# A two-layer transformer block on one core: the first layer's mixture of experts computed on each token's four experts alone, on rows sorted by expert through device memory

**Profile.** One profiled execution on the slowest core, in us unless ns is written; L12 is line 12 of the kernel. 1 busy time (PEld: TensorE's weight loads), 2 busy tenths in 40 slices (PEclk: granted clock), 3 DMA queues, 4 the chain that ended last, 5 costly groups with the idle time before them and its releaser, 6 DMA issues.

```text
span 975.0 us, 17461 instructions
## 1 busy us (share of the span) xinstructions
PE 890.4 (91%) x5653; PEld 778.2 (80%) x5668; DVE 739.2 (76%) x1649; ACT 436.0 (45%) x929; POOL 258.9 (27%) x219
## 2 busy tenths in 40 slices
PE   4889899989998999899899989999998699888888
PEld 2678798879887988888798879888888677887877
DVE  4668858885888588778958885887688688777765
ACT  2345425552654356345525552654345254233331
POOL 6222403140314123223404140313110201243532
PEclk9989899989998999999999989999998989999999
DMA  4140130013101210320130012101300200113131
GB/s 148 39 88 11 66 55 32 11 65 54 43 0 65 54 43 13 81 57 11 64 54 32 11 65 54 43 0 42 77 2 1 78 11 1 45 45 89 44 89 44
DMA packets 25881, 44.49 MB, mean 46 GB/s; under 512 B 2912, under 2 KB 19696, under 8 KB 24832
## 3 DMA queue, kind: packets, MB, share of 16 engines
q1 hardware_dynamic: 19712, 23.20, 10.5%
q0 software_dynamic: 6144, 20.98, 6.3%
HBM read 32.63 MB, written 1.05 MB: 35 GB/s over the span
## 4 chain that ended last, share of the span: by engine, by line
PE 44%; issue 24%; DVE 18%; ACT 6%; POOL 4%; DMA 2%; DVEq 1%; ACTq 1%; SPq 0%; POOLq 0%
PE stage L877 11%; PE stage L879 10%; PE stage L878 10%; DVE pg L1484 3%; DVE ff L1502 3%; POOL edwl L559 3%; DVE sm L1458 2%; DVE pTl L1471 2%; PE ps_s L1073 2%; PE ps_o L878 2%; ACT ff L664 2%; ACT pr L644 2%; PE ps_o L879 1%; PE ps_t L1015 1%; PE ps_o L877 1%
## 5 line engine op out<-in xcount | busy, mean ns | idle before, releaser
L644 ACT ACTIVATE pr<-sm,nm 128x208 f32<-128x208 f32 x128 | 59.7, 466 | 192.6 <-DVE nm L1458 192.4
L877 PE MATMUL stage<-xTh,guwh 128*128 128x512 f32 x256 | 104.6, 409 | 3.7 <-DVE acc L1536 3.7
L500 POOL TENSOR_TENSOR guwl<-gu_raw,guwh 128x512 fp32r<-128x512 f32 x32 | 41.7, 1316 | 242.4 <-ACT guwh L585 242.3
L879 PE MATMUL stage<-xTh,guwl 128*128 128x512 f32 x256 | 101.6, 397 | 0.0
L878 PE MATMUL stage<-xTl,guwh 128*128 128x512 f32 x256 | 101.0, 395 | 0.0
L1536 DVE SCALAR_TENSOR_TENSOR acc<-stage,scores,acc 128x256 f32<-128x256 f32 x128 | 53.1, 477 | 39.6 <-PE stage L879 39.6
L514 POOL TENSOR_TENSOR hhl<-ff,hhh 128x1024 fp32r<-128x1024 f32 x16 | 38.3, 2391 | 162.7 <-ACT hhh L674 162.7
L1015 PE MATMUL ps_t<-ident,pr 128*128 128x128 f32 x256 | 50.8, 280 | 26.1 <-DVE pTl L1471 25.3
L877 PE MATMUL stage<-dnwh,hhh 128*128 128x256 f32 x256 | 74.2, 290 | 0.3
L1015 PEld LDWEIGHTS ps_t<-ident,pr 128*128 128x128 f32 x256 | 33.6, 142 | 50.5 <-DVE pTl L1471 34.1
L878 PE MATMUL stage<-dnwl,hhh 128*128 128x256 f32 x256 | 72.5, 283 | 0.0
(11 more groups left out here) (403 smaller groups left out, 3052.7 us busy)
## 6 DMA issues: line engine op xcount, KB each, us to landing
gu_raw<-in_L_ffn_gate_up_proj POOLq DMA_DIRECT2D x16, 512.0 KB, 3.7
dn_raw<-in_L_ffn_down_proj POOLq DMA_DIRECT2D x16, 256.0 KB, 3.7
vbh<-vph SPq DMA_DIRECT2D x8, 512.0 KB, 4.6
vbl<-vpl SPq DMA_DIRECT2D x8, 512.0 KB, 7.6
eg_raw<-in_L_ffn_w_gate SPq DMA_DIRECT2D x16, 176.0 KB
eg_raw<-in_L_ffn_w_up SPq DMA_DIRECT2D x16, 176.0 KB
ed_raw<-in_L_ffn_w_down SPq DMA_DIRECT2D x16, 176.0 KB
qkv_raw<-in_L_attn_Wq POOLq DMA_DIRECT2D x8, 256.0 KB, 2.9
```

Of the source, the lines that this page charges most:

```text
L500: nc.gpsimd.tensor_tensor(piece[1], piece[2], piece[0].bitcast(F32), ALU.subtract).then_inc(w_lo, 1)
L644: nc.scalar.activation(pr[:, n % 2, 0:KW], sm[:, n % 2, :], ACT.Exp, bias=nm[:, n % 2:n % 2 + 1], scale=-1.0, accum_out=rs[:, n % 2:n % 2 ...
L877: nc.tensor.matmul(out_, a[0], b[0], start=start, stop=False, skip_group_check=True)
L879: return nc.tensor.matmul(out_, a[1], b[0], start=False, stop=stop, skip_group_check=True)
```

**Starting point.**

| | before |
|---|---|
| time, median of 3 (us) | 970.09 (969.04, 970.09, 975.14) |
| span of the profiled execution (us) | 975.0 |
| PE matmul busy | 890.4 us (91%) |
| VectorE busy | 739.2 us (76%) |
| ScalarE busy | 436.0 us (45%) |
| GpSimd busy | 258.9 us (27%) |
| chain that ended last | PE 44%, issue 24%, DVE 18%, ACT 6%, POOL 4% |
| read from device memory | 32.63 MB |
| first layer's loop, from its first global scores to the last addition of the output projection | 48.15 to 771.6 us |

**Computes.**

```python
def _L0_ffn_ref(hidden_states, router_weight, router_bias, gate_up_proj, gate_up_proj_bias, down_proj, down_proj_bias):
    ALPHA, LIMIT, TOP_K = 1.702, 7.0, 4          # E, D = 16, 256
    x = hidden_states.reshape(-1, hdim)          # 1024 x 256
    logits = x @ router_weight.T + router_bias
    top_val, top_idx = jax.lax.top_k(logits, TOP_K)
    top_val = jax.nn.softmax(top_val, axis=-1)
    router_scores = jnp.zeros_like(logits).at[jnp.arange(T)[:, None], top_idx].set(top_val)
    gate_up = jnp.einsum('th,ehd->etd', x, gate_up_proj) + gate_up_proj_bias[:, None, :]
    gate, up = gate_up[..., ::2], gate_up[..., 1::2]
    gate, up = jnp.minimum(gate, LIMIT), jnp.clip(up, -LIMIT, LIMIT)
    glu = gate * jax.nn.sigmoid(gate * ALPHA)
    out = jnp.einsum('etd,edh->eth', (up + 1.0) * glu, down_proj) + down_proj_bias[:, None, :]
    return (out * router_scores.T[:, :, None]).sum(axis=0)

x = x + attn0(layernorm(x)) + ffn0(layernorm(x))   # first layer
x = x + attn1(layernorm(x)) + ffn1(layernorm(x))   # second layer: recurrence and another mixture
```

**Change tried.** The router's choice is turned into a row number for each of the 4096 (token, expert) entries: each expert's entries begin at a multiple of 256 rows, and 31 tiles of 256 rows hold them all, whatever the choice. GpSimd scatters the normalised rows of the tokens, by 32 indirect DMAs of 128 rows, into a zeroed buffer `xs` of 7936 rows in device memory (8.1 MB, zeroed by eight DMAs). Each tile loads its rows and, by a register, its expert's weights; it transposes the rows, computes gate, up and down products for 256 rows, and stores its result in `ys`. At the end of the layer 32 indirect DMAs gather each token's four results, and VectorE adds them by their weights. Before, an expert's 1024 columns took 96 matmuls: 48 of 512 columns and 48 of 256. A tile takes 36 of 256 columns and 4 transposes. The tiles are placed in a pipeline, five to a pair of heads (two in each head's steps and one between the pairs), from the end of the first pair until the middle of the last. The loops over the pairs are unrolled on all engines, and the bias of the down projection comes as a further term of the first pair's output projection.

```diff
+TK = 256
+NTILES = (T * TOPK - EXPERTS) // TK + EXPERTS
+ROWS = NTILES * TK
+TJ = 32
...
+def place(p, b):
+    return 5 * (p - 1) - 2 + b
...
+def units():
+    out = []
+    def add(u, n, by):
+        out.append(((u, n), by))
+    def ffn(q):
+        if tile(q) or tile(q + 3):
+            add("xd", q, ("d" if tile(q + 3) else "") + ("a" if tile(q) else ""))
+        if tile(q + 2):
+            add("f", q + 2, "da")
+    def heads_qk(h):
+        add("q", h, "d")
+        add("k", h, "d")
+    heads_qk(0)
+    for v in range(4):
+        add(f"v{v}", 0, "d")
+    for p in range(PAIRS):
+        for j in range(2):
+            add("sg", 2 * p + j, "a")
+            ffn(place(p, 2 * j))
+            ffn(place(p, 2 * j + 1))
+            if 2 * p + j + 1 < HEADS:
+                heads_qk(2 * p + j + 1)
+        if p + 1 < PAIRS:
+            for v in range(4):
+                add(f"v{v}", p + 1, "d")
+        ffn(place(p, 4))
+        add("wo0", p, "d")
+        add("wo1", p, "d")
+    return out
...
+        ff = s0("ff", [P, 3, T])
+        hh = [s0(f"hh{n}", [P, 2, TK], F32R) for n in "hl"]
+        xrow = s0("xrow", [P, 2, TK // P, H])
+        xgT0 = [s0(f"xgT0{n}", [P, 2, KC, TK], F32R) for n in "hl"]
...
+        xs = nc.dram_tensor("xs", (ROWS, H), F32).ap()
+        ys = nc.dram_tensor("ys", (ROWS, H), F32).ap()
...
+            sp.wait_ge(zeroed, 1)
+            per = ROWS // P * H // 8
+            for n in range(8):
+                sp.dma_start(xs.rearrange("(p r) h -> p (r h)", p=P)[:, n * per:(n + 1) * per],
+                             oT[0][:].rearrange("p j t -> p (j t)")[:, 0:per].bitcast(F32)).then_inc(xs_zeroed, 16)
...
+            def load_rows(n):
+                sp.dma_start(xrow[:, n % 2, :, :], xs[n * TK:(n + 1) * TK, :].rearrange("(t p) h -> p t h", p=P))\
+                    .then_inc(xg_loaded[n % 2], 16)
+            def load_gu(n):
+                e = sp.value_load(eid_i[0:1, n:n + 1], min_val=0, max_val=EXPERTS - 1)
+                sp.dma_start(gu_raw[:], gup[bass.ds(e, 1)].rearrange("a (k p) n -> p (a k) n", p=P)).then_inc(gu_loaded, 16)
...
+            def ffn(q):
+                if tile(q + 5) and q + 5 >= 2:
+                    sp.wait_ge(x_full, q + 4)
+                    load_rows(q + 5)
+                if tile(q):
+                    sp.wait_ge(stage_read_act, seen(("xd", q), "a"))
+                    sp.dma_start(ys[q * TK:(q + 1) * TK, :].rearrange("(t p) h -> p t h", p=P), yo[:, q % 2, :, :])\
+                        .then_inc(y_stored[q % 2], 16)
+                if tile(q + 4) and q + 4 >= 1:
+                    sp.wait_ge(gu_lo, 2 * (q + 4))
+                    load_gu(q + 4)
+                if tile(q + 3) and q + 3 >= 1:
+                    sp.wait_ge(dn_lo, q + 3)
+                    load_dn(q + 3)
+            def load_qkv(p):
+                sp.wait_ge(wq_lo, 3 * p)
+                for n, w in enumerate((wq, wk, wv)):
+                    sp.dma_start(qkv_raw[:, n, :, :], w.rearrange("(k p) (g n) -> g p k n", p=P, n=2 * HD)[p])\
+                        .then_inc(wq_loaded, 16)
+            load_qkv(1)
+            values_copies(0)
+            sp.wait_ge(tiles_known, 1)
+            load_gu(0)
+            load_dn(0)
+            sp.wait_ge(ebias_full, 1)
+            sp.wait_ge(xs_full, TOPK * NT * 16)
+            load_rows(0)
+            load_rows(1)
+            for p in range(PAIRS):
+                if p:
+                    values_copies(p)
+                    ffn(place(p - 1, 4))
+                ffn(place(p, 0))
+                ffn(place(p, 1))
+                if p + 1 < PAIRS:
+                    sp.wait_ge(wo_lo, p + 1)
+                    sp.dma_start(wo_raw[:], wo.rearrange("(g j d) n -> g d j n", j=2, d=HD)[p + 1]).then_inc(wo_loaded, 16)
+                ffn(place(p, 2))
+                if p + 2 < PAIRS:
+                    load_qkv(p + 2)
+                ffn(place(p, 3))
...
+            qkv_lows(0)
+            pool.wait_ge(rows_known, 1)
+            pool.wait_ge(xs_zeroed, 8 * 16)
+            for t in range(NT):
+                for k in range(TOPK):
+                    pool.indirect_dma_start(out=xs, out_offset=bass.IndirectOffsetOnAxis(ap=row_of[:, k, t:t + 1], axis=0),
+                                            in_=xn[:, t, :], in_offset=None).then_inc(xs_full, 16)
+            for p in range(PAIRS):
+                ffn(place(p, 0))
+                ffn(place(p, 1))
+                pool.wait_ge(wo_hi, p + 1)
+                nc.gpsimd.tensor_tensor(wo_piece[1], wo_piece[2], wo_piece[0].bitcast(F32), ALU.subtract)\
+                    .then_inc(wo_lo, 1)
+                ffn(place(p, 2))
+                if p + 1 < PAIRS:
+                    qkv_lows(p + 1)
+                ffn(place(p, 3))
+                ffn(place(p, 4))
+            pool.wait_ge(y_stored[0], 16 * ((NTILES + 1) // 2))
+            pool.wait_ge(y_stored[1], 16 * (NTILES // 2))
+            for t in range(NT):
+                if t >= 4:
+                    pool.wait_ge(combined, t - 3)
+                for k in range(TOPK):
+                    pool.indirect_dma_start(out=comb[t % 4][:, k, :], out_offset=None, in_=ys,
+                                            in_offset=bass.IndirectOffsetOnAxis(ap=row_of[:, k, t:t + 1], axis=0))\
+                        .then_inc(gathered[t % 4], 16)
...
+            def rows_transposed0(n):
+                if tile(n):
+                    stage_free("xd", n - 3)
+                    pe.wait_ge(xg_loaded[n % 2], 16 * (n // 2 + 1))
+                    for k in range(KC):
+                        for t in range(TK // P):
+                            ins = nc.tensor.transpose(x_part(n - 3)[:, k * TK + t * P:k * TK + (t + 1) * P],
+                                                      xrow[:, n % 2, t, k * P:(k + 1) * P], ident[:])
+                    ins.then_inc(x_full, 1)
+            def first_product(n, piece):
+                if tile(n):
+                    g, c = piece // 2, piece % 2
+                    if piece == 0:
+                        stage_free("f", n)
+                        pe.wait_ge(stage_read_dve, seen(("xd", n - 3), "d"))
+                        pe.wait_ge(gu_lo, 2 * (n + 1))
+                    o = stage_of("f", n)[:, g * 512 + c * TK:g * 512 + (c + 1) * TK]
+                    for k in range(KC):
+                        ins = three(o, [guw[m][:, n % 2, k, g, c * P:(c + 1) * P] for m in range(2)],
+                                    [xgT0[m][:, n % 2, k, :] for m in range(2)], k == 0, k == KC - 1)
+                    ins.then_inc(f_full, 1)
+            def second_product(n):
+                if tile(n):
+                    if not tile(n + 3):
+                        stage_free("xd", n)
+                    pe.wait_ge(h_lo, n + 1)
+                    pe.wait_ge(dn_lo, n + 1)
+                    for t in range(TK // P):
+                        for c in range(2):
+                            ins = three(d_part(n)[:, t * H:(t + 1) * H], [hh[m][:, c, t * P:(t + 1) * P] for m in range(2)],
+                                        [dnw[m][:, n % 2, c, :] for m in range(2)], c == 0, c == 1)
+                    ins.then_inc(d_full, 1)
...
+                    q = place(p, 2 * j + s // 4)
+                    scores_of(h, s)
+                    if s == 0:
+                        global_scores(h)
+                    if s % 4 == 0:
+                        rows_transposed0(q + 3)
+                    if s % 4 == 1:
+                        second_product(q)
+                        first_product(q + 2, 0)
+                    if s % 4 == 2:
+                        first_product(q + 2, 1)
+                        first_product(q + 2, 2)
+                    if s % 4 == 3:
+                        first_product(q + 2, 3)
+                    if s >= 1:
+                        if h == 0 and s == 1:
+                            pe.wait_ge(ebias_ready, 1)
+                        transposed(NT * h + s - 1)
+                    if s >= 2:
+                        weighted_values(h, s - 2)
...
+                q = place(p, 4)
+                rows_transposed0(q + 3)
+                second_product(q)
+                for piece in range(4):
+                    first_product(q + 2, piece)
+                pe.wait_ge(wo_lo, p + 1)
+                pe.wait_ge(out_lo, 3 * (p + 1))
+                if p == 0:
...
+            dve.wait_ge(pos_full, 1)
+            dve.wait_ge(scores_ready, 1)
+            pos0 = ps_t[:, NT * EXPERTS:(2 * NT + 1) * EXPERTS].rearrange("p (t e) -> p t e", t=NT + 1)
+            n_thr = T // TK
+            over = w4[:, 0].rearrange("p t e -> p (t e)")[:, 0:EXPERTS * n_thr].rearrange("p (e n) -> p e n", n=n_thr)
+            step(V.tensor_tensor(over, pos0[:, NT, :].unsqueeze(2).broadcast_to([P, EXPERTS, n_thr]),
+                                 thr[:].unsqueeze(1).broadcast_to([P, EXPERTS, n_thr]), ALU.is_gt))
```

(167 more changed lines are left out.)

1006 lines of the change are left out of this document (462 added, 544 removed).

**Effect.** New time over old: 1.0217, so slower.

The change made the kernel slower: 993.71 us (median of 4 runs, 987.27 to 995.73) against 971.88 us (median of 4, 969.04 to 975.14), a ratio of 1.0217 with a 95% interval of 1.0167 to 1.0268. The predicted time was 908 us.

What follows compares the result with a forecast made beforehand. TensorE was taken to set the first layer's pace, VectorE nearly full in the heads' steps, with the gain between heads. The terms 970 - 56 - 18 - 5 + 25 gave about 916, taken as 908 us, range 865 to 955.

Steps and rivals of the forecast that it cites:

- Of TensorE's work 269 us of the experts were to go: First layer's experts: 269 us of TensorE matmuls replaced by about 140 us for 31 tiles, about 129 us less.
- the forecast's prices: TensorE, first layer: a matmul of 512 columns costs 0.23 us, one of 256 columns 0.12 us.
- The step that failed: In a head's steps: length still 2.5 to 2.6 us, with the tiles leaving VectorE about 0.9 us a step.
- the chain from scores over exponential to transposes shows: In a head's steps: with less filling this chain becomes visible; no size of its own was given.
- The rival of the prediction: Indirect DMAs of 3 us or more, zeros and weight loads delay the first layer: 1000 us; slower by over 1%, 0.06.
- Between the heads 8 us a pair: Between heads: down products and VectorE additions leave, a tile comes; some 8 us a pair, 56 us over seven pairs.
- The first pair: First pair of heads: it has only one tile, so another 15 to 20 us are won, 18 in the sum.
- The last pair: Last pair of heads: loses its last tiles' work, a gain of 5 us beside the 8 us a pair.
- The 5 us for the row numbers: Before the first head: computing the row numbers costs about 5 us.
- The last 8 us: Whole kernel: 908 taken instead of about 916, though unrolled code may lose fewer waits than counted, or more.
- The tail of 20 us: End of first layer: about 20 us lost, half the gathers waiting for the additions before them, TensorE idle.

**Why the prediction was wrong.**

The main cause of the measured outcome: the steps of the heads stopped being bound by TensorE and fell onto a serial loop of VectorE and ScalarE, which the tiles' work made longer. Over the six middle pairs the steps took 298.9 us instead of 238.8, and this ate the 37.5 us won between the heads. On top of it came 21 us in which only gathers and their additions ran. With three lengthenings of the loop taken away together (the late load of the gate and up weights, GpSimd's subtractions for them, and the tile's work ahead of the probabilities' high parts in ScalarE's queue) the kernel took 928.4 us, 65 us less, at unchanged TensorE work.

- Of TensorE's work 269 us of the experts were to go and 140 of the tiles to come, 129 less. By the distances of the starts it was 278 and 172, 106 less: 121 of the tiles' 1116 products of gate, up and down ran at the lower clock, 1.2 GHz, against 6 of 1536 before. And these microseconds were not worth as many of time: leaving out another 57 us by the forecast's prices gave nothing (999.2 us against 993.7), at a granted clock of 0.84 instead of 0.94 in the middle pairs, while the second heads' steps kept their length to 0.1 us.
- The step that failed is the forecast that a head's steps stay at 2.5 to 2.6 us. It had VectorE's busy time, 1.35 us of attention and, with the tiles, 0.9 of the expert, found that this fits, and gave the chain through the engines no time. (By its own rows the step before holds 1.3 us of the expert and not 1.0, and 1.35 of attention with a wait in it; that VectorE was nearly full stands.) The steps that grew are set neither by this sum nor by TensorE: each is minimum, exponential, whatever ScalarE has behind it, high part, low part, next minimum, in the order of two queues, or what VectorE itself has in between. Bare it takes 1.78 us. Before, the steps took 2.2 to 2.95 us but for one, with TensorE 96% busy; after, ScalarE's work of a tile (up to four instructions of 0.45 to 0.66 us in one step) and VectorE's stood in the loop openly, in steps of 2.5 to 4.85 us. That with less filling "the chain from scores over exponential to transposes shows" was said, and then given no time.
- GpSimd was left out of the sum. Some of VectorE's instructions take two to four times as long while GpSimd subtracts: the normalisation 1.2 instead of 0.33 us, the product of the gate 1.78 instead of 0.68. By the means this costs VectorE about as much before as after (before: 96 normalisations x 0.105 + 48 gate products x 0.41 + 12 of the global probabilities x 1.11 = 43 us in the middle pairs; after: 96 x 0.28 + 29 x 0.50 = 41 us). That before it lay under TensorE's time and after it lies in the loop is argued from this. Without the 58 subtractions for the gate and up weights the kernel took 975.8 us, 18 less.
- The rival of the prediction said that the weight loads, 31 instead of 16, would stall ScalarE in each pair, and put it in the unlikely 1000 us. It did happen, once a pair: 3.2 us of ScalarE, 3.7 of TensorE, and then 5.4 us at 1.2 GHz. With the weights loaded once the kernel took 975.2 us, 18.5 less. The rest of that rival did not: a scatter or gather costs GpSimd 1.27 us and not 3, and the second pair began 6.6 us earlier than before.
- Between the heads 8 us a pair were forecast; 6.2 were won (37.5 over six pairs).
- The first pair won 7 us instead of 18. TensorE waits there 7.4 us for the copies of the values, 3.3 before; the zeros, which the rival blamed, had landed by 30.1 us and the copies are issued from 47.8 us on. Whether the scatter (38.5 to 79.4 us) or the tiles' first loads beside them do it was not tried.
- The last pair was said to win 13 us and won 14.5. The 5 us for the row numbers before the first head did not show: its first step starts at 48.1 us, 48.0 before. The second layer, given no change, took 3.8 us less; why is open. The last 8 us, from the sum of 916 to 908, had no row behind them.
- The tail of 20 us was right: 20.9 us by the traces, and without gathers and additions the kernel took 975.1 us, 18.6 less.
- ScalarE's order alone, which the loop's shape makes look worth 40 us or more, gave 2: over the six pairs 31.5 us of shorter steps were won, but 12.4 went in the step of each head that now met more of GpSimd's block of subtractions (3.74 to 5.37 and 4.82 to 5.66 us), and 12.6 in other steps and the gaps, whose cause was not tried. Also not tried is whether the order would pay with the low parts alone gone and the loads kept.

**What to carry to other kernels.**

Before an engine's work is cut, follow one turn of the tightest loop through the queues of the others, with everything that stands between its links, and take the longest such turn as the floor; a sum of one engine's busy times is not it. Where several delays share such a loop, take them away together before any one is called worthless: apart they gave 38 us here, together 65. And a result that comes back by many small indirect DMAs needs work to stand over all of them, 40 us here and not the 20 that the last pair still had.

**What the runs showed of the hardware.**

- What a subtraction of 128x512 on GpSimd (1.3 us) costs VectorE: a normalisation of 0.33 us took 1.01 to 1.46 us in the 28 cases that lay wholly beside one, a clip of 0.42 us took 1.26 in the run with ScalarE's order changed, the gate's product of 0.68 us 1.78. VectorE's low parts of the probabilities, which read PSUM, took 0.41 to 0.43 us in all 128 cases.
- TensorE's granted clock fell to 0.50 (1.2 GHz) for 5.4 us behind a wait of 3.74 us at the start of a pair, and the mean over the middle pairs fell with the work: 0.97 before, 0.94 after, 0.84 with two thirds of the gate and up products left out. Where it was at 1.2 GHz a matmul of 256 columns cost 0.21 us by the distance of the starts instead of 0.12: less work for TensorE made part of its remaining matmuls dearer.
- An indirect DMA of 128 rows of 1 KB costs GpSimd 0.97 us and 0.30 us to the next as a scatter, 0.95 and 0.30 as a gather. A gather landed 2.6 to 3.5 us after its issue (median 2.8), a scatter 2.4 to 7.0 (median 2.7).
